# Cross-attention and mixture-of-experts layer: one of four shared-expert chunks computed after the routed tiles, the drain reordered, and setup work moved

**Profiler page.** The page is one execution under the profiler, slowest core; times in us unless marked ns, Lnnn a source line. Parts: engine busy times, 40 slices in busy tenths (PEclk is TensorE's granted clock), DMA queues, the critical chain, the costliest instruction groups (busy, mean ns, idle before and its releaser), DMA issues.

```text
span 251.7 us, 5696 instructions
## 1 busy us (share of the span) xinstructions
PE 223.2 (89%) x1640; PEld 179.2 (71%) x1640; DVE 164.5 (65%) x574; ACT 133.0 (53%) x335; POOL 115.3 (46%) x188
## 2 busy tenths in 40 slices
PE   6987699999999999988699999999999999999500
PEld 5664366666666666665567888999999999999400
DVE  1789556768987878785736572267676766766335
ACT  2247365857575757566124443467667667667100
POOL 3702940252558584828446570035444545445500
PEclk9999689999999999999779999999999999999955
DMA  5970376363404020301021122232232223221176
GB/s 197 341 246 3 88 231 195 106 191 109 130 22 153 24 87 13 97 5 42 15 98 38 43 89 67 55 87 65 67 82 72 64 66 86 69 63 34 42 261 240
DMA packets 23712, 25.06 MB, mean 100 GB/s; under 512 B 4025, under 2 KB 18186, under 8 KB 23682
## 3 DMA queue, kind: packets, MB, share of 16 engines
q1 hardware_dynamic: 20596, 18.83, 25.0%
q0 software_dynamic: 2272, 4.72, 5.8%
q10 hardware_dynamic: 814, 1.15, 1.3%
HBM read 17.84 MB, written 6.85 MB: 98 GB/s over the span
## 4 chain that ended last, share of the span: by engine, by line
PE 73%; DVE 13%; DMA 5%; POOL 4%; issue 2%; ACT 2%; ACTq 0%; POOLq 0%
PE ps L928 14%; PE ps L942 14%; PE ps L751 10%; PE ps L716 8%; PE ps L877 6%; PE ps L734 6%; DVE mx L1023 3%; DMA eo<-expert_out_scratch 2%; PE ps L684 2%; DVE mx L1026 2%; PE ps L916 2%; DVE pT L1034 2%; PE ps L864 2%; POOL sorted_scratch L464 2%; PE ps L866 1%
## 5 line engine op out<-in xcount | busy, mean ns | idle before, releaser
L532 POOL DMA_INDIRECT expert_out_scratch<-ysw,xg x39 | 37.3, 957 | 49.7 <-DVE ysw L1226 49.4
L464 POOL DMA_INDIRECT sorted_scratch<-yr,sloti x32 | 31.7, 991 | 28.0 <-DVE sloti L1110 20.5
L942 PE MATMUL ps<-W,hT 128*128 x312 | 41.3, 276 | 0.2 <-issue 0.2
L928 PE MATMUL ps<-tx,w 128*128 128x128 f32 x312 | 41.2, 275 | 0.0
L1233 DVE TENSOR_SCALAR hT<-ps,bT 128x128 f32<-128x128 f32 x78 | 23.8, 347 | 25.3 <-PE ps L928 25.3
L942 PEld LDWEIGHTS ps<-W,hT 128*128 128x128 f32 x312 | 38.0, 192 | 0.4 <-issue 0.3
L928 PEld LDWEIGHTS ps<-tx,w 128*128 128x128 f32 x312 | 37.9, 192 | 0.0
L734 PE MATMUL ps<-ident,probs 128*128 128x128 f32 x208 | 30.8, 282 | 0.3 <-ACT pT L567 0.3
L567 ACT COPY pT<-ps 128x512 f32<-128x512 f32 (+2 forms) x48 | 23.4, 545 | 14.6 <-PE ps L734 14.4
L716 PE MATMUL ps<-cT,q 64*128 64x512 f32 (+2 forms) x128 | 28.0, 546 | 2.8 <-ACT probs L557 2.8
L653 ACT ACTIVATE hT<-ps,bT 128x128 f32<-128x128 f32 x78 | 24.3, 363 | 11.3 <-PE ps L928 11.3
(11 more groups left out here) (183 smaller groups left out, 363.3 us busy)
## 6 DMA issues: line engine op xcount, KB each, us to landing
W<-in_L_ffn_ew_dram SPq DMA_DIRECT2D x16, 256.0 KB, 5.0
craw<-in_ctx_dram SPq DMA_DIRECT2D x8, 384.0 KB
cpv<-in_ctx_dram SPq DMA_DIRECT2D x8, 384.0 KB
xg<-sorted_scratch SPq DMA_DIRECT2D x39, 66.0 KB, 2.0
eo<-expert_out_scratch SPq DMA_DIRECT2D x4, 256.0 KB, 4.9
eo<-expert_out_scratch ACTq DMA_DIRECT2D x4, 256.0 KB, 5.4
out_dram<-xa SPq DMA_DIRECT2D x4, 256.0 KB, 2.5
xa<-in_x_dram SPq DMA_DIRECT2D x1, 768.0 KB, 5.6
```

The costliest lines, as they stand in the source:

```text
L464: gp.indirect_dma_start(xs_d, bass.IndirectOffsetOnAxis(sloti[b % 2][:, s, k:k + 1], 0), yr[b % YB][:, s, k, :], None).then_inc(sorted_in[ ...
L532: gp.indirect_dma_start(eo_d, bass.IndirectOffsetOnAxis(xg[t % XG][:, DST:DST + 1].bitcast(U32), 0), ysw[t % YW][:], None).then_inc(scatte ...
L928: last = mm(ps[:, 1 + 2 * (t % 2) + j // 2, (j % 2) * P:(j % 2 + 1) * P], w1[t % 3][:, j * P:(j + 1) * P], tx[t % 2][:], start=True, stop= ...
L942: last = mm(ps[:, 5 + t % 2, 0:D], hT[t % 2][:, j, :], W[:, e[-2], H + j * P:H + (j + 1) * P], start=(j == 0), stop=(j == HB - 1))
```

**Old kernel.**

| | before |
|---|---|
| time, median of 3 runs | 253.0 us (251.19 to 255.0) |
| the profiled execution: time, span | 253.43 us, 251.7 us |
| its mean granted TensorE clock | 0.947 |
| busy: TensorE (PE) | 223.2 us, 89% |
| VectorE (DVE) | 164.5 us, 65% |
| ScalarE (ACT) | 133.0 us, 53% |
| GpSimd (POOL) | 115.3 us, 46% |
| chain that ended last, by engine | PE 73%, DVE 13%, DMA 5%, POOL 4% |

**Computes.**

```python
# attention: layernorm(x) against ctx, one head of 128, added to x
q = ln(x) @ Wq + bq; k = ctx @ Wk + bk; v = ctx @ Wv + bv
x = x + softmax(q @ k.T) @ v
# feed-forward on y = ln(x): a shared expert for all 2048 tokens, and the top 2 of 8 routed ones
normed = y * rsqrt(mean(y**2) + 1e-8) * norm_weight
shared = relu(normed @ sw1 + sb1) @ sw2 + sb2            # 128 -> 512 -> 128
probs  = sigmoid(normed @ router_w.T); scores, idx = top_k(probs, 2)
w      = scores / (sum(scores) + 1e-6)
routed = sum over the two of w * (relu(normed @ ew1[e] + eb1[e]) @ ew2[e] + eb2[e])
x = x + shared + routed
```

**Change tried.** Chunk 3 of the shared expert (blocks 12 to 15) is computed behind the 39 routed tiles; its sum goes to bank 7, and VectorE adds it before it adds the routed results. The three blocks 0 to 2 are started ahead of the last sequence's product with the context, which is split in two. The order of the drain on TensorE, ScalarE, VectorE and GpSimd is new. Four of the eight blank-row writes are issued by ScalarE, and all eight loads of `eo` by SyncE. In the setup, the weight transposes come ahead of the first keys and queries; on VectorE the statistics of sequences 4 to 7 move from the pass b = 0 to b = 1, and the split of sb2 to b = 2.

```diff
         def places_at(n):
-            k = 6 if n == B - 3 else 7
+            k = 5 if n == B - 3 else 7
...
         LAG = 3
+        LATE = SH - HB
+        SUM_BANK = [4, 5, 4, 7]
...
# sync
             sp.wait_ge(tails, 1)
-            for e in range(E):
+            for e in range(E // 2):
                 r = sp.value_load(taili[0:1, e:e + 1], min_val=0, max_val=E * R)
                 nc.sync.dma_start(xs_d[bass.ds(r, P), :], blank[:, e, :]).then_inc(zero_in, 16)
...
-            for c in range(NC):
-                nc.sync.dma_start(expert_rows(2 * c), expert_rows_d(2 * c)).then_inc(eo_in[c], 16)
+            for b in range(B):
+                nc.sync.dma_start(expert_rows(b), expert_rows_d(b)).then_inc(eo_in[b // 2], 16)
...
# gpsimd
-            rstd_first(3, slice(8, NT))
             add_value_bias(1)
...
+                if b == 1:
+                    rstd_first(3, slice(8, NT))
...
-            sort_rows(B - 4)
+            sort_rows(B - 4, (0,))
             rstd(B - 2)
+            sort_rows(B - 4, (1,))
+            sort_rows(B - 3, (0,))
             rstd(B - 1)
-            sort_rows(B - 3)
+            sort_rows(B - 3, (1,))
             sort_rows(B - 2)
             sort_rows(B - 1)
...
# scalar
+            act.wait_ge(setT, 1)
+            a.copy(wqT[:], ps[:, 0, 0:D]).then_inc(wqT_out, 1)
             keysT(0)
-            queriesT(0)
-            act.wait_ge(setT, 3)
-            a.copy(wqT[:], ps[:, 0, 0:D]).then_inc(wqT_out, 1)
             act.wait_ge(setM, 1)
             a.copy(wqk[:], ps[:, 0, 0:2 * KD + 1]).then_inc(setM_out, 1)
+            queriesT(0)
...
+            def fill_tail(e):
+                act.wait_ge(tails, 1)
+                r = act.value_load(taili[0:1, e:e + 1], min_val=0, max_val=E * R)
+                nc.scalar.dma_start(xs_d[bass.ds(r, P), :], blank[:, e, :]).then_inc(zero_in, 16)
+            attn_out(B - 2)
+            prob_groups(2 * B - 1, (0, 1))
+            relu_shared(0)
+            normedT(B - 3)
+            relu_shared(1)
+            relu_shared(2)
+            logits(B - 3)
+            normedT(B - 2)
+            attn_out(B - 1)
...
+            for n in range(8, LATE):
                 relu_shared(n)
+                fill_tail(n - 8 + E // 2)
...
             slot_tiles(act, cycle, e0, 0)
-            for u in range(YW):
-                act.wait_ge(scattered[u], 16 * ((SLT - u + YW - 1) // YW))
-            for c in range(NC):
-                nc.scalar.dma_start(expert_rows(2 * c + 1), expert_rows_d(2 * c + 1)).then_inc(eo_in[c], 16)
+            for n in range(LATE, SH):
+                relu_shared(n)
...
# tensor
             keep_clock(14)
-            keysT(0)
             pe.wait_ge(setup_in, 16 * 6)
...
+            keysT(0)
...
+                if b == LAST:
+                    pe.wait_ge(slots_out, b - 3)
                 if b >= 3:
                     normedT(b - 3)
...
             places(B - 4)
             turns(2 * B - 1, (0, 1))
             project(B - 2)
-            normedT(B - 3)
+            up(0)
             turns(2 * B - 1, (2, 3))
             pe.wait_ge(slots_out, B - 3)
+            normedT(B - 3)
+            up(1)
+            up(2)
             router(B - 3)
-            attend(B - 1, 0, NKT)
+            attend(B - 1, 0, 6)
+            pe.wait_ge(lg_out, B - 2)
+            normedT(B - 2)
+            attend(B - 1, 6, NKT)
+            places(B - 3)
+            router(B - 2)
+            project(B - 1)
+            up(3)
+            down(0)
...
+            places(B - 1)
+            up(8)
+            for n in range(9, LATE):
+                down(n - 4)
+                up(n)
+            down(LATE - 4)
...
-            down(SH - 3)
+            down(LATE - 3)
             cycle(0, window(e0, 0))
-            down(SH - 2)
+            down(LATE - 2)
             cycle(1, window(e0, 1))
-            down(SH - 1)
+            down(LATE - 1)
             slot_tiles(pe, cycle, e0, 2)
+            up(LATE)
+            up(LATE + 1)
+            up(LATE + 2)
+            down(LATE)
+            up(LATE + 3)
+            for n in range(LATE + 1, SH):
+                down(n)
...
# vector
             stats1(0, 4)
-            norm1(0)
-            keysT(0)
             dve.wait_ge(setT, 3)
...
+            norm1(0)
             v.tensor_copy(bqrep[:], cols[:, BQ:BQ + 1].broadcast_to([P, P])).then_inc(setT_out, 1)
+            keysT(0)
...
+                if b == LAST:
+                    slots(b - 4)
                 if b >= 1:
                     prob_groups(2 * b - 1)
...
-                if b >= 4:
+                if 4 <= b < LAST:
                     slots(b - 4)
                 row_max(2 * b + 1)
-                if b == 0:
+                if b == 1:
+                    stats1(8, NT)
+                if b == 2:
                     dve.wait_ge(rest_in, 16 * 6)
                     ch.step(v.tensor_copy(sb2h[:], sb2r[:]))
...
-                    stats1(8, NT)
...
-            prob_groups(2 * B - 1)
-            normedT(B - 3)
             slots(B - 4)
             x1(B - 2)
             stats2(B - 2)
+            prob_groups(2 * B - 1)
+            normedT(B - 3)
             row_sums(B - 1)
+            norm2(B - 2)
             route(B - 3)
-            norm2(B - 2)
+            normedT(B - 2)
+            slots(B - 3)
             x1(B - 1)
             stats2(B - 1)
-            normedT(B - 2)
-            slots(B - 3)
             route(B - 2)
             norm2(B - 1)
+            slots(B - 2)
             normedT(B - 1)
-            slots(B - 2)
             route(B - 1)
+            slots(B - 1)
             add_shared(0)
-            slots(B - 1)
...
             add_shared(1)
+            cycle(1, window(e0, 1))
             add_shared(2)
-            cycle(1, window(e0, 1))
-            add_shared(3)
             slot_tiles(dve, cycle, e0, 2)
+            add_shared(NC - 1)
```

More of the change, by code:

```diff
@@ L318, in expert_rows_d @@
             return eo_d[TOPK * b * LQ:TOPK * (b + 1) * LQ, :].rearrange("(p s k) d -> p (s k d)", p=P, s=2)
-        PROJECT_AT, YT6_AT, PLACES5_AT, ROUTER6_AT, YT7_AT, ROUTER7_AT, PLACES7_AT = 0, 1, 1, 2, 4, 5, 7
         LAG = 3
+        LATE = SH - HB
+        SUM_BANK = [4, 5, 4, 7]
         block = st.enter_context(nc.Block())
@@ L457, in norm2, with sort_rows @@
                 last.then_inc(ln2, 1)
-            def sort_rows(b):
+            def sort_rows(b, halves=(0, 1)):
                 pool.wait_ge(slots_out, b + 1)
-                for s in range(2):
+                for s in halves:
                     for k in range(TOPK):
@@ L614, in _ @@
                 prob_groups(2 * b, (2, 3))
-            attn_out(B - 2)
-            prob_groups(2 * B - 1, (0, 1))
-            normedT(B - 3)
-            logits(B - 3)
-            attn_out(B - 1)
             def relu_shared(n):
@@ L627, in relu_shared @@
                 a.activation(sh[j][:], ps[:, j, :], ACT.Relu, bias=cols[:, B1 + j:B1 + j + 1]).then_inc(relu_out, 1)
-            for n in range(SH):
-                relu_shared(n)
-                if n == YT6_AT:
-                    normedT(B - 2)
[L633 to L641, removed]
+            def fill_tail(e):
[11 more added lines that the diff above has]
+            attn_out(B - 1)
+            logits(B - 2)
+            relu_shared(3)
+            relu_shared(4)
+            relu_shared(5)
+            normedT(B - 1)
+            relu_shared(6)
+            logits(B - 1)
+            relu_shared(7)
+            for n in range(8, LATE):
+                relu_shared(n)
+                fill_tail(n - 8 + E // 2)
+            act.wait_ge(tables, 1)
+            e0 = experts(act, 0)
             def cycle(i, e):
@@ L796, in _ @@
             tr(ps[:, 2, 0:NCOL], rows[:], ident[0:NCOL, 0:NCOL]).then_inc(setT, 1)
-            queriesT(0)
-            keep_clock(6)
+            keysT(0)
             pe.wait_ge(wqT_out, 1)
@@ L802, in _ @@
             mm(ps[:, 1, 0:1], wk2T[:, 0:2 * KD], cols[:, BQ:BQ + 1], start=True, stop=True).then_inc(setM, 1)
+            queriesT(0)
             pe.wait_ge(setT_out, 4)
             mm(ps[:, 2, 0:1], bqrep[:], cols[:, BK:BK + 1], start=True, stop=True).then_inc(setM, 1)
+            keep_clock(3)
             pe.wait_ge(setM_out, 1)
@@ L848, in _, with up @@
                     attend(b - 1, 6, NKT)
-            places(B - 4)
-            turns(2 * B - 1, (0, 1))
-            project(B - 2)
-            normedT(B - 3)
-            turns(2 * B - 1, (2, 3))
-            pe.wait_ge(slots_out, B - 3)
-            router(B - 3)
-            attend(B - 1, 0, NKT)
-            def up(n, xs):
-                j = n % HB
+            def up(n):
+                c, j = n // HB, n % HB
+                pe.wait_ge(yT_out, 2 * c + 2)
                 wait(pe, relu_out, n - 3)
-                w = slice(j * P, (j + 1) * P)
+                xs, w = slice(c * CH, (c + 1) * CH), slice(j * P, (j + 1) * P)
```

(42 more changed lines are left out.)

**Effect.** Change in run time: -3.3%.

| | before | changed |
|---|---|---|
| time, median | 254.0 us (251.19 to 256.35, 4 runs) | 243.81 us (243.0 to 243.99, 4 runs) |
| ratio to before, 95% interval | | 0.9665 [0.9596, 0.9735] |
| the profiled execution: time, span | 253.43 us, 251.7 us | 243.8 us, 242.1 us |
| its mean granted clock | 0.947 | 0.979 |
| busy: PE, DVE, ACT, POOL | 223.2, 164.5, 133.0, 115.3 us | 220.7, 165.5, 133.0, 115.7 us |

The account below looks back on a forecast made before the run. VectorE was taken to set the pace at the start, TensorE and the routing chain in the drain, the routed results' loads at the end; 2.5 + 4 + 5.5 - 0.5 = 11.5 us, 253.0 to 241.5 us, range 236.5 to 248.5.

Parts of the forecast that it names:

- Start: Pass b = 0: moving eight statistics of 1.56 us and the sb2 split to TensorE-bound passes saves 2.5 us.
- the shorter setup chain: In the setup: a shorter chain, counted within the 2.5 us forecast for the start, with no size of its own.
- Drain: Before the last product with the context: three `up` blocks fill TensorE's hole and the clock holds, together 4 us saved.
- Chunk 3: Ahead of the routed tiles: four `up` and `down` pairs, 6.3 us, leave TensorE's list; 5.5 us saved.
- should not hold: Ahead of the tiles: eight blank writes, 8.52 us in one queue, take about half over two, so do not delay tiles.
- End: After the last tile: the four pairs and the add just fit VectorE's 6.75 us idle; one load queue may cost 0.5 us.
- The strongest way to the other side: Tiles start where they did; chunk 3 becomes extra work delaying the adds by 1 to 2 us: 252 us.

**Why the prediction was right, and which steps of it were not.**

The forecast was 241.5 us (236.5 to 248.5), faster by over 2% with a chance of 0.86. Measured: 254.0 to 243.81 us, ratio 0.9665 [0.9596, 0.9735]. The direction and the size hold. Of the four terms, the drain came near its size, the start was twice as large as forecast, the end cost somewhat more, and chunk 3 brought next to nothing. That the sum came within 2.3 us is in part luck: the start made up for chunk 3.

**What made the kernel faster.** Two things of about equal weight: TensorE's idle time and the slow clock behind it went, once early in the attention and once in the drain. First, statistics for later sequences no longer stand between the first row maxima: with them put off alone, in the kernel before, the way from the 1st to the 16th row maximum fell from 98.90 to 94.16 us (93.64 in the changed kernel), and the kernel took 251.72 us instead of 254.38, with the weight transposes moved as well 249.5 us. Second, the drain ahead of the tiles lost its hole: with the changed kernel's drain and setup but chunk 3 back ahead of the tiles, the way from the 16th row maximum to the last tile's result was 118.74 us against 124.93 before, and that kernel took 245.04 us, 4.5 us less than with the setup part alone. Its ratio to before, 0.963, is not told apart from the changed kernel's 0.9665. Moving the chunk, the first item of the change, brought 1.9 us to the last result in the traces, of which the end took back 0.7, and nothing that the times show.

**Start, forecast -2.5 us, with "the shorter setup chain included".** Too small, and with a part that nothing bears out: the whole setup part brought 4.9 us. The work on VectorE that was put off delayed the third row maximum by 1.8 us; the other 2.9 us of the 4.7 were lost because TensorE, kept waiting, was busy 0.49 of 2 us and then got a clock of 0.50, half of full speed, for nearly 7 us (0.70, 0.50, 0.50 and 0.59 in the four windows from 26 to 34 us). The price of a delay was read off the durations of the delayed instructions, and the clock of the stretch behind it was not looked at. That the setup chain became shorter is not shown: the first row maximum started at 12.0 to 15.7 us in six kernels with the transposes moved, and at 12.3 and 16.8 us in two without.

**Drain, forecast -4 us: three `up` blocks fill the hole, and the clock holds.** The mechanism is right and the term about right. In the changed kernel the windows from 116 to 128 us have TensorE busy for 6.00 of 6 us at a clock of 1.00 (3.42 and 5.33 us, the second at 0.53, before), and the last sequence's products with the context took 3.47 instead of 5.76 us. With chunk 3 ahead of the tiles, the way from the 16th row maximum to the last result was 6.2 us shorter than before, and 4.7 us shorter than with the setup part alone, whose drain has the old code (118.74, 124.93 and 123.46 us); the times of that pair are 245.04 and 249.5 us. The three `up` blocks were not tried without the rest of the new order, so what they alone are worth is not shown.

The Trainium skill, "TensorE: Matmul & The Clock Gate", section "HAM oscillation — how this bites in real kernels", describes this loss: the array waits for a DMA, is throttled meanwhile, and the next products start at the lower rate. The trace of the changed kernel agrees: eight products took 1.92 us behind a hole of 3.32 us, and 1.06 us where 28 dummy transposes filled it. With the loads of the results in two queues and nothing else changed, the order in time was another: behind a hole of 3.12 us the first eight products still took 1.06 us, and the eight from 147.20 us on, 2.9 us later, 1.92 us. The clock (0.94 from 144 to 146 us, 0.50 from 146 to 148) fell there after the work had begun again.

**Chunk 3, forecast -5.5 us, since the row writes "should not hold" the tiles.** This is the step that failed. They did hold them, by 3.32 us. The changed kernel's TensorE was through with its list, idled 3.32 us until the first sorted rows landed at 146.8 us, and then worked at the lower clock (0.72 over the 6 us from 146). Counted from the 16th row maximum, TensorE's list ended at 35.45 us; with the chunk ahead of the tiles it had lasted until the first tile at 42.30 us. Of these 6.85 us, 3.32 went to the hole and 1.66 to the slow clock behind it, and 1.87 us remained at the last result. With the hole filled by dummy transposes the kernel took 242.0 us, 3.0 us less than with the chunk ahead on the same chip. The clock was then 1.00 over these 6 us, and the eight products behind it took 1.06 us. The rows waited for three things that end close together: the fourth blank-row write of SyncE's queue (issued by 142.15 us), the fourth of ScalarE's, which stands behind a relu (issued at 141.87, landed 2.35 us later, the last by the trace), and GpSimd's last scatter (issued by 141.74). The forecast priced the eight writes but never added up when the rows would be there and compared it with the end of TensorE's list; before the change the two had met within half a microsecond (first row load issued at 157.31 us, 2.0 us to land; first tile at 159.68 us), with no slack to spend. With all eight blank-row writes in one queue the hole was 7.39 us and the kernel took 246.88 us.

The Trainium skill, "DMA: Bandwidth & Descriptors", section "Anatomy of one DMA — SWDGE (gpsimd) path", gives a DMA of that path about 2 us of fixed time, most of it until the last byte is confirmed in the target memory. These writes and row loads are another path's, and the trace has the same size: 2.35 us for ScalarE's last blank write and a median of 1.9 us for a row load of 66 KB. Two of them in a row stand between the last write and the first tile.

**End, forecast +0.5 us.** It cost 1.55 us in the profiled pair (17.12 against 15.57 us from the last result to the end), and between 0.25 and 1.55 us over the three kernels with this end (16.19 to 17.12) and the three with the old one (15.57 to 15.94). The forecast took the result at 235.12 us for the last tile's; that one came at 236.13. Chunk 3 did not quite fit beside the loads: the first add of routed results came 7.58 us behind the last result, right behind chunk 3's add, and 6.62 us with the chunk ahead of the tiles. Putting every second load back on ScalarE, behind chunk 3's relus, did not help: the end took 18.72 us and the kernel 243.95 us. With one queue and the chunk ahead of the tiles the end took 16.41 us, 0.5 to 0.8 more than with the old one, in one trace; one queue was not tried as the only change.

**The strongest way to the other side, 252 us,** had the tiles start where they did and chunk 3 become mere extra work. Half of it came: the row path and not TensorE set the start. But that path itself had come forward by 12.4 us (first row load at 157.31 before, 144.94 after): 3.1 us as the 16th row maximum came earlier, 5.2 us by the drain's new order (46.11 to 40.95 us from there, all eight writes in one queue both times), and 4.1 us by the second queue (36.83 us).

**What to carry to other kernels.**

Taking work off the busiest engine ahead of a barrier pays only down to the time at which the next data is there. Add up that path too, and compare, before work is moved; what lies between is idle time, and if the clock falls in it, more is lost than the hole. A few microseconds of another engine's work that nobody needs yet can cost TensorE more than they last in the same way, here 4.7 us for a delay of 1.8: look for a low granted clock right behind a short wait, and fill a hole that must stay with real work, or with dummy transposes.

**What the runs showed of the hardware.**

Six small weight loads, all issued by 3.4 us on ScalarE's queue, had landed at 6.11, 6.31, 6.43, 6.74, 7.57, 7.83 and 8.59 us in seven executions, beside the large loads of x and the context. The first row maximum came between 12.0 and 16.8 us, mostly later where the landing was later, though not in strict order (7.57 us gave 15.72, 7.83 us gave 15.19), and by more than the lateness: with the same code for the setup, 6.43 us gave 12.02, and 7.57 us gave 15.72. This is one traced execution of each kernel; how much one kernel's executions are spread by it is not shown.

In two of them the landing was nearly the same and the row maximum was not: 6.31 us gave 12.14, and 6.11 us (the changed kernel) gave 14.47. The timeline of TensorE has four dummy transposes in each, first in the changed kernel

```profile
11.49 1.06 PE L800 MATMUL ps<-ident 128*128 128x128 f32 x4
```

and in the one with the setup part alone

```profile
9.70 0.60 PE L789 MATMUL ps<-ident 128*128 128x128 f32 x4
```

The same instructions took 1.06 and 0.60 us, though the granted clock reads 1.00 in the windows of both. The lengths are those found elsewhere at the two levels: eight such products took 1.92 us at the slow clock and 1.06 us at full clock. Ahead of them, four transposes of the context took 1.11 us in four of the six kernels with the transposes moved, and 0.66 us in the two whose first row maximum came at 12.0 and 12.1 us. So the clock, beside the landing, bears on the first row maximum, and in the first microseconds of these traces the durations tell it and that column does not.
